# Interleaving the next batch's projections with the cross queries of a fused decoder block

### What does this kernel compute?

```python
h = _layernorm(x)                                     # "y0"
h = h + attention(layernorm(h), w_attn, b_attn, w_proj, b_proj)   # "y1" is layernorm(h)
h = h + (new_gelu(layernorm(h) @ w_fc.T + b_fc) @ w_mlp_proj.T + b_mlp_proj)   # "y2"
x = x + h
q, k, v = _layernorm(x) @ Wq.T, ctx @ Wk.T, ctx @ Wv.T    # "y3"; heads of 16 channels
x = x + softmax(where(mask, q @ k.T / 4, -1e9)) @ v @ Wo.T
x = x + experts(_layernorm(x), top 2 of 8)            # "y4"
```

### Which lines change?

The output bias is now added to the whole residual by GpSimd in the middle of self attention (`BIAS_AFTER`). The residual of the first batch is copied from `y0` by a transfer. The turned tokens of chunk 0 for the cross queries are placed between the two pairs of down products of chunk 1. In the loop the next batch's `y1T` and `v` of chunk 0 come after the cross queries of chunk 0, its first product `qk` between the turned tokens and the query products of chunk 1, and the rest after those; the products go by half, then chunk, then query or key. The cross queries are loaded into `qs` by quads (64 KB each, 6 for a quad and chunk): quads 0 and 1 ahead of the cross attention, quad g + 2 after the row of maxima of quad g. The first maxima of quad 0 wait for their own chunk, those of the later quads for both chunks of their quad.

```diff
--- before.py
+++ after.py
@@ -176,7 +176,7 @@
 SUM_OF, XSUM_OF = sums_of(SELF), sums_of(CROSS)
 N_ST, N_XST = len(SUM_OF), len(XSUM_OF)
 N_SUM, N_XSUM = SUM_OF[-1] + 1, XSUM_OF[-1] + 1
-ADD_AFTER = sum(e[0] == "st" for e in SELF[:SELF.index(("pieces", UNITS[-2]))]) + 1
+BIAS_AFTER, ADD_AFTER = (sum(e[0] == "st" for e in SELF[:SELF.index(("pieces", unit))]) + 1 for unit in (UNITS[3], UNITS[-2]))
 ROWS = [e[1] for e in SELF if e[0] == "row"]
 XROWS = [e[1] for e in CROSS if e[0] == "row"]
 
...
@@ -195,22 +195,30 @@
 
 
 
-QKV_STAGES = [(("v", 0), TPC // 2), ("qk", KC * NCH), (("v", 1), TPC // 2), ("qk2", KC * NCH)]
-
-
 def chunks(name, uses):
     return [((name, c), uses) for c in range(NCH)]
 
 
-FIRST_QKV = first_uses(chunks("y1T", KC) + [("qk", 2 * NCH), (("v", 0), TPC // 2), (("v", 1), TPC // 2), ("qk2", 2 * NCH)])
+def products(start, stop):
+    return [(("qk", m), 1) for m in range(start, stop)]
+
+
+FIRST_QKV = first_uses(chunks("y1T", KC) + products(0, 2 * NCH) + [(("v", 0), TPC // 2), (("v", 1), TPC // 2)] + products(2 * NCH, 2 * KC * NCH))
+
+
+def middle(more):
+
+    own = [(("mlp", 1, 0), 1), (("y3T", 0), KC), (("mlp", 1, 1), 1), (("xq", 0), KC)]
+    if not more:
+        return own + [(("y3T", 1), KC), (("xq", 1), KC)]
+    own += [(("y1T", 0), KC), (("v", 0), TPC // 2), (("y3T", 1), KC)] + products(0, 1) + [(("xq", 1), KC), (("y1T", 1), KC)] + products(1, 2)
+    return own + [(("v", 1), TPC // 2)] + products(2, 2 * KC * NCH)
 
 
 def stages(more):
 
     return ([("attn", banks(SELF))] + chunks("oT", KC) + chunks("proj", TPC // 2) + [("ctx", 2 * KC)]
-            + chunks("y2T", KC) + chunks("mlp", TPC // 2)
-            + [(("y3T", 0), KC), (("xq", 0), KC), (("y3T", 1), KC), (("xq", 1), KC)]
-            + (chunks("y1T", KC) + QKV_STAGES if more else [])
+            + chunks("y2T", KC) + [(("mlp", 0), TPC // 2)] + middle(more)
             + [("xattn", banks(CROSS))] + chunks("xoT", KC) + chunks("xproj", TPC // 2) + chunks("y4T", KC) + [("gate", 1), ("rank", 1)])
 
 
...
@@ -468,8 +478,8 @@
                 last = nc.tensor.transpose(bank[:, t * P:(t + 1) * P], src[:, c * TPC + t, k * P:(k + 1) * P], ident[:])
             last.then_inc(d_full, 1)
 
-    def high_parts(act, u0, dst, c):
-        for k in range(KC):
+    def high_parts(act, u0, dst, c, ks_=range(KC)):
+        for k in ks_:
             act.wait_ge(d_full, u0 + k + 1)
             nc.scalar.copy(dst[0][:, k, cut(c)], psd[:, (u0 + k) % ND, :]).then_inc(hi_done, 1)
 
...
@@ -509,13 +519,15 @@
                     last = mm3(bank[:, t * C:(t + 1) * C], cols(actT, k, slice(i * P, (i + 1) * P)), cols(w, k, slice(0, C)), k == 0, k == KC - 1)
             last.then_inc(d_full, 1)
 
+    def add_pair(dve, u, c, n):
+        i = c * TPC + 2 * n
+        dve.wait_ge(d_full, u + 1)
+        both = res[:, i:i + 2, :].rearrange("p t c -> p (t c)")
+        nc.vector.tensor_tensor(both, psd[:, u % ND, :], both, ALU.add).then_inc(d_free, 1)
+
     def add_to_residual(dve, u0, c):
         for n in range(TPC // 2):
-            i = c * TPC + 2 * n
-            dve.wait_ge(d_full, u0 + n + 1)
-            both = res[:, i:i + 2, :].rearrange("p t c -> p (t c)")
-            last = nc.vector.tensor_tensor(both, psd[:, (u0 + n) % ND, :], both, ALU.add)
-            last.then_inc(d_free, 1)
+            add_pair(dve, u0 + n, c, n)
         dve.wait_ge(d_free, u0 + TPC // 2)
 
 
...
@@ -575,16 +587,6 @@
         sp.wait_ge(stack_in, QUAD_LOADS * 16)
         for n in range(2, 2 * KC):
             sp.wait_ge(qk_out[n], NCH * 16)
-
-    def bias_of_next_residual(c):
-
-        part = slice(c * TPC, (c + 1) * TPC)
-        nc.gpsimd.tensor_tensor(y0[:, part], y0[:, part], bp_s[:].unsqueeze(1).to_broadcast([P, TPC, C]), ALU.add).then_inc(res_ready, 1)
-
-    def start_residual(c):
-
-        part = slice(c * TPC, (c + 1) * TPC)
-        nc.gpsimd.tensor_tensor(res[:, part], y0[:, part], bp_s[:].unsqueeze(1).to_broadcast([P, TPC, C]), ALU.add).then_inc(res_ready, 1)
 
     def qkv_pool(pool, start, stop, send=False):
         for m in range(start, stop):
...
@@ -594,15 +596,11 @@
                 pool.wait_ge(qk_pieces, m + 1)
                 pool.dma_start(qk_dram[n, :, :, cut(c)], piece[:, n % 2, :, cut(c)]).then_inc(next_out[m], 16)
 
-    def qk_use(first, m):
-
-        return first["qk2"] + m - EARLY_QK if m >= EARLY_QK else first["qk"] + m
-
     def qkv_scalar(act, first, start, stop, out_landed=None):
         for m in range(start, stop + 1):
             if m < stop:
                 n, c = QK[m]
-                u = qk_use(first, m)
+                u = first["qk", m]
                 if n >= 2:
                     if out_landed is None:
                         act.wait_ge(qk_out[n - 2], NCH * 16)
...
@@ -675,10 +673,13 @@
             sp.dma_start(slots_dram.rearrange("(p r) w -> p r w", p=P), empty[:]).then_inc(cleared, 16)
             sp.dma_start(y_dram[N:N + P, :], zeros[:]).then_inc(cleared, 16)
             sp.dma_start(out[N:N + P, :], zeros[:]).then_inc(cleared, 16)
+            sp.wait_ge(ln_done, NORMS_QKV["y0"] + 1)
+            sp.dma_start(res[:], y0[:]).then_inc(res_in, 16)
             for m in range(EARLY_QK):
                 pieces_out(sp, m)
             sp.wait_ge(lo_dve, 2)
-            sp.wait_ge(res_ready, NCH)
+            sp.wait_ge(ln_done, NORMS_QKV["y1"] + 1)
+            sp.wait_ge(res_in, 16)
             for n in range(2):
                 sp.wait_ge(qk_out[n], NCH * 16)
             for dst, src in quad_loads(0):
...
@@ -740,10 +741,6 @@
                 pool.wait_ge(xk_ones, r + 5)
             inverse_deviation(pool, NORMS_QKV["y0"], 1e-5)
             inverse_deviation(pool, NORMS_QKV["y1"], 1e-10)
-            pool.wait_ge(ln_done, NORMS_QKV["y1"] + 1)
-            pool.wait_ge(loaded, 7 * 16)
-            for c in range(NCH):
-                start_residual(c)
             qkv_pool(pool, 0, EARLY_QK)
             for name in POOL_SPLITS:
                 low_of_weight(pool, nc.gpsimd, name, lo_pool)
...
@@ -908,20 +905,28 @@
                         sp.dma_start(ks2[t * D:(t + 1) * D, k * HH:(k + 1) * HH, 0:S2],
                                      xk_dram[:, KPIECE[t], k, :].rearrange("(h d) s -> d h s", d=D)).then_inc(xk_in, 16)
 
-                for c in range(NCH):
-                    for k in range(KC):
-                        sp.wait_ge(xq_out[XQ.index((c, k))], (b + 1) * 16)
-                        for t in range(NTERM):
-                            sp.dma_start(qs[t * D:(t + 1) * D, c, k * HH:(k + 1) * HH, :],
-                                         xq_dram[k, :, QPIECE[t], cut(c)].rearrange("(h d) t -> d h t", d=D)).then_inc(xq_in[k], 16)
-                if more:
-                    sp.wait_ge(res_ready, NCH)
+                def cross_queries(g, c, landed):
+                    k, h = g * Q4 // HH, g * Q4 % HH
+                    sp.wait_ge(xq_out[XQ.index((c, k))], (b + 1) * 16)
+                    for t in range(NTERM):
+                        sp.dma_start(qs[t * D:(t + 1) * D, c, g * Q4:(g + 1) * Q4, :],
+                                     xq_dram[k, h * D:(h + Q4) * D, QPIECE[t], cut(c)].rearrange("(h d) t -> d h t", d=D)).then_inc(landed, 16)
+
+                cross_queries(0, 0, xq_in[0])
+                cross_queries(0, 1, xq_in[1])
+                for c in range(NCH):
+                    cross_queries(1, c, xq_later)
+                if more:
+                    sp.wait_ge(ln_done, NORMS["y1"] + 1)
                     sp.dma_start(y0_dram, y0[:]).then_inc(y0_out, 16)
                 if not more:
 
-                    sp.wait_ge(d_full, FIRST["mlp", NCH - 1] + TPC // 2)
+                    sp.wait_ge(d_full, FIRST["mlp", 1, 1] + 1)
                 for g, row in enumerate(XROWS):
                     maximum_rows(len(ROWS) + g, row)
+                    if g + 2 < GROUPS:
+                        for c in range(NCH):
+                            cross_queries(g + 2, c, xq_later)
                     if not more:
                         for w, e in EARLY[g * len(EARLY) // GROUPS:(g + 1) * len(EARLY) // GROUPS]:
                             sp.dma_start(expert_raw[w][:, e, :], (w1, w2)[w][e]).then_inc(expert_in[w], 16)
...
@@ -950,15 +955,17 @@
             def _(pool):
                 nc.gpsimd.memset(ctx_s[:, :, S2:], 0.0).then_inc(xk_ones, 1)
                 pool.wait_ge(xk_ones, 1)
-                def tokens_and_bias(n):
-
+                def additions(n):
+
+                    if n == BIAS_AFTER:
+                        nc.gpsimd.tensor_tensor(res[:], res[:], bp_s[:].unsqueeze(1).to_broadcast([P, NT, C]), ALU.add).then_inc(res_ready, 1)
                     if n == ADD_AFTER:
                         pool.wait_ge(xr_in, 16)
                         nc.gpsimd.tensor_tensor(xr[:], xr[:], bml_s[:].unsqueeze(1).to_broadcast([P, NT, C]), ALU.add).then_inc(xb_ready, 1)
                         pool.wait_ge(xb_ready, 1)
```

(169 more changed lines are left out.)

### What did one profiled run look like?

How to read it: one execution, slowest core, us unless ns; L and a number is a source line. 1 busy time by engine, 2 the same in 40 slices (tenths; PEclk the granted TensorE clock), 3 DMA queues, 4 the chain that set the end, 5 groups by cost and what they waited for, 6 DMA issues and landing times. The chain is left out here.

```text
span 1955.0 us, 32885 instructions
## 1 busy us (share of the span) xinstructions
PE 1586.5 (81%) x10699; PEld 1014.8 (52%) x10700; DVE 1163.0 (59%) x2882; ACT 805.0 (41%) x1600; POOL 590.1 (30%) x694
## 2 busy tenths in 40 slices
PE   4699887978997879699888796998858809999992
PEld 3243575443435754434367534443744407888881
DVE  6776463547754644588455446773425456877882
ACT  3266533333665324246643241565423443333330
POOL 5101144210012352000134420001330045877784
PEclk9699998887999989789999797999988959999996
DMA  5542207122512081243022612432243343443446
GB/s 175 90 54 56 44 16 154 56 74 38 66 44 44 16 180 34 75 61 55 28 58 35 154 32 76 59 55 87 61 74 93 105 91 55 65 63 64 65 65 113
DMA packets 111826, 138.30 MB, mean 71 GB/s; under 512 B 38660, under 2 KB 91804, under 8 KB 109236
## 3 DMA queue, kind: packets, MB, share of 16 engines
q1 hardware_dynamic: 86004, 83.62, 21.9%
q0 software_dynamic: 25680, 52.86, 12.5%
HBM read 89.97 MB, written 54.13 MB: 74 GB/s over the span
## 5 line engine op out<-in xcount | busy, mean ns | idle before, releaser
L1028 ACT ACTIVATE probs<-psa 128x512 f32<-128x512 f32 (+3 forms) x928 | 428.0, 516 | 396.2 <-PE psa L1359 239.1
L1154 DVE TENSOR_REDUCE negp<-psd 128x1 f32<-128x512 f32 (+3 forms) x768 | 385.0, 552 | 127.3 <-PE psd L1350 95.5
L1348 PE MATMUL psd<-ks,qs 96*128 96x512 bf16 (+3 forms) x768 | 268.8, 364 | 38.3 <-PEq L404 18.0
L1356 PE MATMUL psa<-qs,ks 98*128 98x512 bf16 (+3 forms) x768 | 251.9, 342 | 19.3 <-DMA qs<-mrow 12.8
L1295 PE MATMUL psv<-probs,v 128*32 128x512 f32 (+4 forms) x2048 | 235.3, 534 | 0.0
L857 POOL CAST mpiece<-negp 128x16 bf16<-128x16 f32 (+1 forms) x48 | 9.6, 200 | 638.0 <-DVE negp L1139 340.9
L1348 PEld LDWEIGHTS psd<-ks,qs 96*128 96x128 bf16 x768 | 77.3, 101 | 211.3 <-DVE negp L1154 135.9
L1159 DVE TENSOR_REDUCE negp<-psd 128x2 f32<-128x308 f32 x256 | 112.0, 474 | 95.0 <-PE psd L1448 93.1
L1356 PEld LDWEIGHTS psa<-qs,ks 98*128 98x128 bf16 x768 | 75.9, 100 | 90.4 <-ACT probs L1028 35.7
L1350 PE MATMUL psd<-hide_q,identb 128*128 128x128 bf16 x512 | 120.8, 239 | 0.0
L1359 PE MATMUL psa<-hide_k,identb 128*128 128x128 bf16 x512 | 111.2, 224 | 0.0
(11 more groups left out here) (280 smaller groups left out, 3869.3 us busy)
## 6 DMA issues: line engine op xcount, KB each, us to landing
qs<-xq_pieces SPq DMA_DIRECT2D x96, 128.0 KB, 6.8
ks<-qk_pieces SPq DMA_DIRECT2D x78, 128.0 KB, 4.3
qs<-qk_pieces SPq DMA_DIRECT2D x156, 64.0 KB, 5.8
qk_pieces<-piece POOLq DMA_DIRECT2D x24, 384.0 KB, 3.1
w_raw<-w SPq DMA_DIRECT2D x16, 512.0 KB, 4.9
xq_pieces<-piece POOLq DMA_DIRECT2D x16, 384.0 KB, 6.4
moe_second_sum<-moe_tokens SPq DMA_DIRECT2D x33, 128.0 KB, 2.6
y<-x SPq DMA_DIRECT2D x4, 1024.0 KB, 5.6
```

The costliest lines, as they stand in the source:

```text
L1028: nc.scalar.activation(probs[:, n % PR, off:], psa[:, n % NA, off:], ACT.Exp, scale=D ** -0.5).then_inc(exp_done, 1)
L1154: nc.vector.tensor_reduce(negp[:, slot_, a // CH, at:at + 1], psd[:, u % ND, 0:b - a], AX.X, ALU.max, negate=True).then_inc(d_free, 1)
L1348: last = nc.tensor.matmul(bank[:, 0:bnd - a], qs[0:KS, i // TPC, h, i % TPC * P:(i % TPC + 1) * P], ks[0:KS, h, a:bnd], start=True, stop=n ...
L1356: last = nc.tensor.matmul(bank[:, off:], ks[0:KSM, h, j * P:(j + 1) * P], qs[0:KSM, c, h, off:], start=True, stop=not diag)
```

### How long did it take before?

| | |
|---|---|
| time, median of 3 runs | 1959.03 us (1955.1 to 1968.73) |
| profiled execution, own time | 1956.77 us |
| its span | 1955.0 us |
| TensorE busy | 1586.5 us (81%) |
| VectorE busy | 1163.0 us (59%) |
| ScalarE busy | 805.0 us (41%) |
| GpSimd busy | 590.1 us (30%) |
| TensorE clock granted, mean | 0.896 of full speed |
| 302 to 339 us: TensorE, GpSimd busy; DMA share | 28.22 us, 18.50 us; 0.98 |
| 1446.5 to 1471.5 us: TensorE busy; DMA share | 3.58 us; 1.02 |

### What happened to the run time?

Run time went down by 2.5%.

The changed kernel took 1914.05 us (median of 4 runs, 1905.11 to 1917.63) beside 1958.34 us for the kernel before (4 runs); the ratio is 0.9752, with a 95% interval of 0.9723 to 0.978. So it is faster by 2.5%, some 44 us. In the profiled execution, whose own time was 1915.54 us, the span fell from 1955.0 to 1913.8 us. TensorE was busy for 1578.0 us (82%) at a mean granted clock of 0.897; before it was 1586.5 us (81%) at 0.896.

A forecast was written before the change was run, and what follows sets the result against it. The prediction took TensorE to be held between MLP and cross attention by waits, not by its matmuls. It summed 24 + 12 + 2 - 6 = 32 us off 1959, so 1927 us, range 1905 to 1950.

The forecast's parts named there:

- The waits in the loop: Between MLP and cross attention, in three batches with a successor: 8 of 14 us of TensorE's waits back each, 24 us.
- 14 us of TensorE's waits a batch: Between MLP and cross attention: 5.9 us for actT_lo, 5.3 us for query-key rests, 3.1 us before the first cross maxima.
- filling TensorE's waits for `actT_lo`: After the MLP: next batch's products go into these 5.9 us waits; part of the 24 us, with no size of its own.
- The bias out of GpSimd's chain: Before the next batch's pieces: two additions leave GpSimd's chain; part of the 24 us, with no size of its own.
- The last batch: Before its cross attention: 12 us back from TensorE's 20.8 us wait for all 24 loads, plus 2 us from down products.
- the 19.2 us from the first issue to the last: Last batch, 24 cross-query loads: read as time of issue alone, within TensorE's 20.8 us wait for them to land.
- The 2 us for the down products around the turns: Last batch, end of the MLP: 2 us gained from the down products placed around the turned tokens.
- The late quads: Cross attention: loads of quads 2 and 3, issued behind a maximum row, cost 1.5 us of waiting per batch, 6 us.
- The 0.8 us for one load: Cross attention: issue time per load behind a maximum row; 12 loads take 10 us, after 2.5 us for the row's transfers.
- The other side: Late stores hold current queries too, late quads stall TensorE 5 us twice in each of four batches: 1985 us; slower 0.09.

### Why was the prediction right?

The forecast was 1927 us, from 24 us in the loop, 12 + 2 us in the last batch and 6 us lost behind late loads. The measured change is 44 us in place of 32, in the forecast direction, and 1914.05 us lies in the range of 1905 to 1950. Its terms were off in both directions: the loop gave 34 us in place of 24, the last batch 9 in place of 14, and the 6 us behind late loads were not lost. So some of the nearness of the sum is luck.

**The main cause.** The gain comes from the loads of the cross queries, 64 KB by 4 heads in place of 128 KB by 8. SyncE's queue issues one every 0.47 us whatever its size, so the old loads asked for about 280 GB/s where 132 were moved, piled up, and held back every store behind them; the new ones ask for about 140. With these loads alone the kernel before took 1914.54 us (ratio 0.9761, 0.973 to 0.9792), as good as the whole change (0.9752). With the old loads put back the changed kernel took 1941.82 us. In the loop it is the size of the loads that counts, not that half of them come later: with all of them in 64 KB ahead of the cross attention, in its fastest execution, the stretch from the store of context pieces to the first row of maxima took 88.6, 87.9 and 87.3 us, against 97.6 to 99.7 us before and 87.3 to 87.8 us with the whole change. What it does can be seen in the stores of pieces of 384 KB, whose landing frees a buffer for ScalarE: those of the cross queries of the second 512 tokens, behind the first loads, landed in 2.9 to 3.4 us in place of 8.6 to 10.7. With the old 8 heads and number of packets but 64 KB a load they landed in 4.1 to 4.6 us, and the kernel took 1936.21 us; so most of it is the bytes of one issue, and what the rest is stays open.

**The waits in the loop (forecast 8 us a batch, 24 us in all).** The forecast took part of TensorE's waits between the MLP and the cross attention as won. The mechanism, stores behind the loads and ScalarE waiting for them, was right; the size was too small, and this is the term that failed most. Measured were 10.35, 11.64 and 12.11 us, 34.1 us in all. The forecast counted 14 us of TensorE's waits a batch and took part of them. TensorE's idle time there fell by 21.1 us in the three batches, close to the 24. The other 13.0 us are busy time, 236.5 us before and 223.6 us after for the same matmuls; in batch 3 the granted clock of the stretch rose from 0.86 to 0.90, but in batch 2 it was 0.90 in both while the busy time fell by 3.4 us. What shortened it is not shown; a sum of waits leaves this share out.

**The part of the new order.** The forecast counted filling TensorE's waits for `actT_lo`, the low parts of the turned tokens, with the next batch's products as a source of the gain. They did shrink (in batch 2 from 5.9 to 2.7 us), but the time was not there: the new loads alone, with these waits at 5.9 us, give the same total. With the old loads the order and the bias give 1.0% (1941.82 us, ratio 0.9902), and a likely reason is that they put work between a store and the next use of its buffer; with stores that land in some 3 us there is little left to hide. The forecast did not say which of the three parts carried the 24 us, and so could not see that two of them covered the same wait.

**The bias out of GpSimd's chain.** By itself it gave nothing (ratio 1.0005, 0.9988 to 1.0021). In the new order it is needed, for a reason that the forecast did not have: with the bias put back the changed kernel took 1931.37 us, and each loop batch 4.7 to 5.8 us more. VectorE's scaling of 4 token tiles then took 7.91 us in place of 2.84, beside GpSimd's 4.77 us of additions, while GpSimd itself was idle for 7.00 us before its next piece.

**The last batch (forecast 12 + 2 us).** Measured were 8.64 us. The loads did their part: alone they gave 11.5 us (83.90 to 72.39 us), close to the 12, of which 4.0 came with the small loads all ahead and 7.5 more with half of them deferred. But the reading behind the 12 was in part wrong: the 19.2 us from the first issue to the last were not issue alone. The 24 issues at 0.47 us make 11 us; in the rest SyncE waited for the stores of the second 512 tokens, which landed after 8.7 and 10.4 us behind the first loads. The 2 us for the down products around the turns did not come; the order cost 2.9 us instead. It put VectorE's scaling of the second 512 tokens behind the rests of the first ones' queries, at the time of GpSimd's subtractions, where it took 3.87 us in place of 1.39, and TensorE waited 5.5 us for it. With the scaling put first again the wait was 3.0 us and the stretch 72.99 us, but the whole kernel took 1929.14 us, which this stretch does not explain.

**The late quads (forecast 6 us lost).** The forecast had the loads of the last two of four groups of heads, now issued within the cross attention, come too late for their maxima. Nothing was lost. The stretch of the cross attention took 70.41, 70.26, 70.36 and 69.60 us, before it was 70.29, 70.16, 70.29 and 69.46, and TensorE waited for no load of the last three groups. The 12 loads behind a row were issued in 5.7 to 6.6 us, not in the forecast 10 us. The 0.8 us for one load was the same misreading, 19.24 us over 24 with the wait for the stores in it; one issue takes 0.43 us in both kernels, for 128 KB as for 64. These loads landed in 2.2 to 4.1 us.

The other side, a loop held by stores and late quads at 1985 us, did not come. That late stores would hold more in the new order did not show even with the old loads put back into it: the loop's stretches were then 3 to 6 us shorter than in the kernel before.

The Trainium skill, "DMA: Bandwidth & Descriptors", section "Queues, rings and completion order", says that each DMA engine takes turns between the queues that have work. From that rule, as an estimate, a store beside one other full queue would take about twice as long. The trace has more than that: 8.6 to 10.7 us beside the 128 KB loads, 2.9 to 3.4 us beside those of 64 KB, about three times as long. So the trace agrees that stores and loads share the engines, and not with the factor of two; there the measurement decides.

The Trainium skill, "SBUF — State Buffer", section "Who interferes with whom", says that a tensor_scalar of VectorE in its two-port mode and a GpSimd instruction exclude each other for the whole instruction. The trace agrees in its times, though it does not name the mode: the 1.39 us that the scaling takes alone and GpSimd's busy time beside it (1.28, 2.41 and 6.05 us) add up to 2.7, 3.8 and 7.4 us, and it took 2.84, 3.87 and 7.91 us.

### What carries over to other kernels?

When stores free the buffers that an engine waits for, look at what else is in the DMA engines at that moment, and time the landing of the store with and without it; cutting the loads was worth more here than moving work into the wait. Compare what a queue asks for, bytes of one issue over its 0.47 us, with what lands: above it the queue piles up. The price of small loads is the issuing itself: with all 48 ahead, the first row of maxima of the last batch could only go out behind the last of them. Before the length of a queue's row is divided by its count, look whether the queue waited within it. Two parts that shorten the same wait do not add: ask of each what it would give once the other is in. Before an instruction of GpSimd is put into "idle" time, look at what VectorE does then, and price the wait it makes for that engine.

### What did the runs show of the hardware that was not expected?

The issue of a load on SyncE's queue took 0.43 us (median) for 128 KB and for 64 KB alike, and loads onto 16 partitions were moved at some 130 to 150 GB/s in either form. So the bytes of one issue decide for the most part whether the loads pile up: with 128 KB the time to landing grew from 4.3 to 9.9 us over 12 loads, with 64 KB by 4 heads it stayed at 2.1 to 4.4 us, and with 64 KB by 8 heads at 2.4 to 4.6 us.

The DMA share does not tell the two apart. Here are four windows in the last batch in the view by windows; the last two columns are DMA share and GB/s. First the kernel before, with the end of a store in the window:

```profile
1457.00:1470.00 13.00, 0.00 (x0) 0.00 (x0) 0.00 (x0) 0.00 (x0) 0.00 (x0) 0.50 1.11 191
```

then the kernel with small loads, all ahead, where only such loads ran in each of these windows:

```profile
1420.00:1424.00 4.00, 1.49 (x9) 1.21 (x10) 0.91 (x3) 0.00 (x0) 0.00 (x0) 0.50 1.04 148
1424.00:1437.00 13.00, 7.40 (x42) 5.08 (x40) 7.01 (x16) 0.00 (x0) 0.45 (x2) 0.50 0.49 127
1426.00:1436.00 10.00, 5.40 (x31) 3.49 (x28) 5.14 (x12) 0.00 (x0) 0.45 (x2) 0.50 0.50 138
```

The same loads of 64 KB by 4 heads show a share of 1.04 at 148 GB/s, right behind a store, and of 0.50 at 138 GB/s a little later. So a share near 1 does not say that more is moved. That it counts packets which wait in a queue already backed up would fit, also with values above 1; it was not isolated. Loads of 64 KB with 512-byte packets, cut by tokens, showed 1.05 from 1440 to 1446 us, at 170 GB/s with a store among them.

The scaling of tokens on VectorE went from 1.39 to 7.91 us beside GpSimd, while VectorE's subtractions from PSUM of 128x512 elements kept their 0.69 us.
